# First expert's weights split and block table made in the first layer's last item; third layer's first low parts on VectorE

## The diff under test

The copies and subtractions that split the first expert's weights move from the start of the second block into the last item of the first (the period in which only `e` is there); ScalarE makes the six copies, and GpSimd and VectorE three subtractions each. `high_w` gets a fixed place, which the copies may write once the last item's attention outputs are made. The table of blocks is made on VectorE at the end of the first block. SyncE loads the rows of two turns ahead of the third layer's weights, and GpSimd asks for the second expert's weights once those rows are there. In the third block a gather whose item is known when the program is built reads its row indices where they are stored, without a copy; the gate's low part and the first item's low part are made by VectorE.

```diff
+def first_low(to_engine, g, piece):
+
+    at = place_of(0, piece)
+    return to_engine.tensor_tensor(g["low_w"][:, at], g["first_raw"][:, at.start - FIRST_AT:at.stop - FIRST_AT],
+                                   g["high_w"][:, at].bitcast(F32), ALU.subtract)
...
+        FIRST_ORDER, FIRST_POOL, FIRST_DVE = (0, 2, 1, 3, 4, 5), (0, 2, 4), (1, 3, 5)
...
+            def first_expert_low(pieces):
+                for piece in pieces:
+                    pool.wait_ge(first_high, FIRST_ORDER.index(piece) + 1)
+                    first_low(nc.gpsimd, g, piece).then_inc(first_split, 1)
...
                 work(a, bias_share)
+                if s is None and e is not None:
+                    first_expert_low(FIRST_POOL[:1])
                 work(e, x2_power)
+                if s is None and e is not None:
+                    first_expert_low(FIRST_POOL[1:])
                 work(r, rope_add, 1)
                 work(a, x1_power)
...
+            def first_expert_high():
+
+
+                act.wait_ge(g["first_raw_in"], 16 * (CC + 1))
+                for half in range(HALVES):
+                    act.wait_ge(lo_done[half], done(B - 1))
+                    act.wait_ge(y_ps[half], done(B - 1))
+                for piece in FIRST_ORDER:
+                    at = place_of(0, piece)
+                    nc.scalar.copy(g["high_w"][:, at], g["first_raw"][:, at.start - FIRST_AT:at.stop - FIRST_AT]).then_inc(first_high, 1)
...
                 work(r, conv_high)
+                if s is None and e is not None:
+                    first_expert_high()
                 work(s, peaks_turned, 0)
...
                 work(a, channel_mix)
+                if s is None and e is not None:
+                    first_expert_low(FIRST_DVE[:1])
                 work(e, residual2)
                 work(e, x2_stats)
                 work(r, rotate, 1)
                 if r is None and a is not None:
                     weights_low()
                 work(e, residual3)
+                if s is None and e is not None:
+                    first_expert_low(FIRST_DVE[1:])
...
+            count_i, whole, first, gap, owner, skip, base, owner_i, base_i, up_i, last_i, turns_i = [
...
+            step(nc.vector.scalar_tensor_tensor(count_i[:, :], g["next"][:, :], P - 1.0, g["consts"][:, REGION0:REGION0 + E0],
+                                                ALU.add, ALU.subtract))
...
+            step(nc.vector.tensor_tensor(up_i[:, :], up_i[:, :], last_i[:, :], ALU.add))
...
+    g["high_w"] = nc.alloc_sbuf_tensor_at("high_w", [P, WEIGHTS], F32R, offset=HIGH_AT)
+    g["low_w"] = nc.alloc_sbuf_tensor_at("low_w", [P, WEIGHTS], F32R, offset=g["weights_at"])
...
-            sp.wait_ge(table, BASE_STEPS)
...
             load(0, range(LANES))
+
+            load(1, range(LANES))
             for lane in range(LANES):
-                sp.wait_ge(rows_in[lane], 16)
+                sp.wait_ge(rows_in[lane], 32)
             g["late"]["load"](sp)
-            with sp.Fori(1, turns) as it:
+            with sp.Fori(2, turns) as it:
+                store(it - 2, range(LANES))
                 load(it, range(LANES))
-                store(it - 1, range(LANES))
+            store(turns - 2, range(LANES))
             load(turns, range(rest))
             store(turns - 1, range(LANES))
...
-            pool.wait_ge(table, TABLE_STEPS)
-            for piece in FIRST_POOL:
-                pool.wait_ge(high_made, FIRST_ORDER.index(piece) + 1)
-                low_part(nc.gpsimd, 0, piece).then_inc(split, 1)
+            pool.sem_inc(split, PIECES)
             for lane in range(LANES):
-                pool.wait_ge(rows_in[lane], 16)
+                pool.wait_ge(rows_in[lane], 32)
             fetch(1, ups)
             fetch(1, downs)
...
-            act.wait_ge(g["first_raw_in"], 16 * (CC + 1))
-            for piece in FIRST_ORDER:
-                nc.scalar.copy(high_w[:, place_of(0, piece)], first_raw(piece)).then_inc(high_made, 1)
...
-            step(nc.vector.scalar_tensor_tensor(count_i[:, :], g["next"][:, :], P - 1.0, g["consts"][:, REGION0:REGION0 + E0],
-                                                ALU.add, ALU.subtract))
...
-            for piece in FIRST_DVE:
-                dve.wait_ge(high_made, FIRST_ORDER.index(piece) + 1)
-                low_part(nc.vector, 0, piece).then_inc(first_split, 1)
...
-            pe.wait_ge(table, TABLE_STEPS)
...
-            pe.wait_ge(first_split, len(FIRST_DVE))
...
-                nc.gpsimd.tensor_copy(slot_now[:, :], g["slot"][:, bass.ds(s * CH, CH)]).then_inc(slot_set, 1)
-                pool.wait_ge(slot_set, done(s))
+                if isinstance(s, int):
+                    now = g["slot"][:, s * CH:(s + 1) * CH]
+                    pool.sem_inc(slot_set, 1)
+                else:
+                    now = slot_now
+                    nc.gpsimd.tensor_copy(slot_now[:, :], g["slot"][:, bass.ds(s * CH, CH)]).then_inc(slot_set, 1)
+                    pool.wait_ge(slot_set, done(s))
                 pool.sem_inc(gather_held, 1)
                 for ch in range(CH):
                     nc.gpsimd.indirect_dma_start(out=added[:, ch, :], out_offset=None, in_=d["slots"],
-                                                 in_offset=bass.IndirectOffsetOnAxis(ap=slot_now[:, ch:ch + 1], axis=0)).then_inc(gathered, 16)
+                                                 in_offset=bass.IndirectOffsetOnAxis(ap=now[:, ch:ch + 1], axis=0)).then_inc(gathered, 16)
 
...
             def u_low(s):
+                if isinstance(s, int) and s == 0:
+                    return
                 pool.wait_ge(uT_done, done(s))
...
-            def gate_low():
-                pool.wait_ge(high_made, 2)
-                low_part(gateT_parts, gateT[:, :, :]).then_inc(low_made, 1)
...
             def up_weights():
+                dve.wait_ge(high_made, 2)
+                nc.vector.tensor_tensor(gateT_parts[1][:, :, :], gateT[:, :, :], gateT_parts[0][:, :, :].bitcast(F32), ALU.subtract) \
+                    .then_inc(gate_low, 1)
                 dve.wait_ge(ready, 2)
                 nc.vector.tensor_tensor(up_w[:, :, :, :].rearrange("p c e h -> p (c e) h"),
                                         w["up"][:, :, :, :].rearrange("p c e h -> p (c e) h"),
                                         lnT[:, 0, :, :].rearrange("p c e -> p (c e)").unsqueeze(2).to_broadcast([P, CC * E1, FH]),
                                         ALU.mult).then_inc(weighted, 1)
+
+                dve.wait_ge(uT_done, done(0))
+                nc.vector.tensor_tensor(uT_parts[1][:, :, :], uT[:, :, :], uT_parts[0][:, :, :].bitcast(F32), ALU.subtract) \
+                    .then_inc(uT_low, 1)
 
```

More of the change, by code:

```diff
@@ L86, with place_of @@
 FIRST_AT = DOWN_AT[0]
+HIGH_AT = 71680
+def place_of(e, piece):
+    at = UP_AT[e] + piece * PIECE if piece < UPS else DOWN_AT[e] + (piece - UPS) * PIECE
+    return slice(at, at + PIECE)
+def first_low(to_engine, g, piece):
+    at = place_of(0, piece)
+    return to_engine.tensor_tensor(g["low_w"][:, at], g["first_raw"][:, at.start - FIRST_AT:at.stop - FIRST_AT],
+                                   g["high_w"][:, at].bitcast(F32), ALU.subtract)
 def done(i, n=1, k=0):
@@ L246, in attention_layer @@
         scattered = sem("scattered")
+        table = sem("table")
+        first_high = sem("first_high")
+        first_split = sem("first_split")
+        FIRST_ORDER, FIRST_POOL, FIRST_DVE = (0, 2, 1, 3, 4, 5), (0, 2, 4), (1, 3, 5)
         scatter_held = sem("scatter_held")
@@ L837, in x2_stats, with first_expert_low @@
                 minus_mean(2).then_inc(x2_step, 1)
+            def first_expert_low(pieces):
+                for piece in pieces:
+                    dve.wait_ge(first_high, FIRST_ORDER.index(piece) + 1)
+                    first_low(nc.vector, g, piece).then_inc(first_split, 1)
             def residual3(s):
@@ L905, in _, with step @@
             pipeline(dve, period, scale_first, lambda: dve.wait_ge(loaded, n_loads))
+            count_i, whole, first, gap, owner, skip, base, owner_i, base_i, up_i, last_i, turns_i = [
+                g[n] for n in "count_i whole first gap owner skip base owner_i base_i up_i last_i turns_i".split()]
+            steps = 0
+            def step(ins):
+                nonlocal steps
+                steps += 1
+                ins.then_inc(table, 1)
+                dve.wait_ge(table, steps)
@@ new lines, in _ @@
+            step(nc.vector.scalar_tensor_tensor(count_i[:, :], g["next"][:, :], P - 1.0, g["consts"][:, REGION0:REGION0 + E0],
+                                                ALU.add, ALU.subtract))
+            step(nc.vector.tensor_scalar(count_i[:, :], count_i[:, :], -P, None, ALU.bitwise_and))
+            step(nc.vector.tensor_scalar(whole[:, :], count_i[:, :], float(P), None, ALU.max))
+            nc.vector.tensor_scalar(gap[:, :], whole[:, :], -1.0, float(N), ALU.mult, ALU.add)
```

(71 more changed lines are left out.)

## The computation

```python
expert_idx = jnp.argmax(logits, axis=-1)
...
for e in range(E):
    gv = h @ expert_wv[e]
    gate_raw, value = jnp.split(gv, 2, axis=-1)
    y = gate_raw * jax.nn.sigmoid(gate_raw) * value @ expert_proj[e]
    out = out + jnp.where((expert_idx == e)[..., None], y, 0.0)
```

## The kernel as it stood

| | |
|---|---|
| time, median of 3 runs | 807.5 us (806.51 to 808.0) |
| profiled execution, its own time | 809.92 us |
| its span | 808.0 us |
| TensorE busy in the span | 671.6 us |
| TensorE busy, 360 to 365 us | 0.00 us of 5, granted clock 0.50 |
| TensorE busy, 370 to 375 us | 1.35 us of 5, granted clock 0.50 |
| TensorE busy, 375 to 380 us | 0.00 us of 5, granted clock 0.50 |
| TensorE busy, 385 to 390 us | 5.00 us of 5, granted clock 1.00 |
| TensorE busy, 600 to 605 us | 1.12 us of 5, granted clock 0.50 |

### One profiled run, no edit

One profiled execution on the slowest core, in us unless ns is written; L12 is line 12 of the kernel. 1 busy time (PEld: TensorE's weight loads), 2 busy tenths in 40 slices (PEclk: granted clock), 3 DMA queues, 4 the chain that ended last, 5 costly groups with the idle time before them and its releaser, 6 DMA issues. The chain is left out here.

```text
span 808.0 us, 15050 instructions
## 1 busy us (share of the span) xinstructions
PE 671.6 (83%) x5000; PEld 519.3 (64%) x5001; DVE 503.1 (62%) x1142; ACT 316.5 (39%) x544; POOL 257.5 (32%) x282
## 2 busy tenths in 40 slices
PE   1458999999999988732998999998838899999986
PEld 1346766667676665421787888887727677777764
DVE  3557789888889756227565444445425777777551
ACT  2235756648485564313222222221013443343430
POOL 2241424324242431026580000056045344443210
PEclk9988999999999998655999999999958999999996
DMA  8392101010500000004960000094010011110000
GB/s 213 109 350 81 28 1 40 0 39 13 182 8 7 15 2 14 1 26 125 327 234 19 26 26 26 26 337 124 14 46 14 27 39 39 39 40 26 27 14 13
DMA packets 50823, 55.27 MB, mean 68 GB/s; under 512 B 19264, under 2 KB 46816, under 8 KB 48992
## 3 DMA queue, kind: packets, MB, share of 16 engines
q1 hardware_dynamic: 41184, 30.86, 12.5%
q0 software_dynamic: 7200, 23.07, 8.5%
q10 hardware_dynamic: 2400, 0.84, 0.5%
HBM read 39.30 MB, written 15.47 MB: 68 GB/s over the span
## 5 line engine op out<-in xcount | busy, mean ns | idle before, releaser
L1506 PE MATMUL eps<-high_w,ehT_high 128*128 x152 | 62.6, 412 | 15.8 <-DVE ehT_low L1446 12.7
L1454 DVE TENSOR_TENSOR act_rows<-act_rows,eps 128x512 f32<-128x512 f32 x38 | 26.1, 688 | 78.7 <-PE eps L1508 59.1
L812 DVE TENSOR_REDUCE qs<-ps_att 128x4 fp32r<-128x1024 f32 (+1 forms) x48 | 57.1, 1220 | 16.4 <-PE ps_att L1012 16.4
L1507 PE MATMUL eps<-low_w,ehT_high 128*128 x152 | 61.1, 402 | 0.0
L1508 PE MATMUL eps<-high_w,ehT_low 128*128 x152 | 60.9, 401 | 0.0
L1267 POOL TENSOR_TENSOR low_w<-raw_w,high_w 128x1024 fp32r<-128x1024 f32 x18 | 43.0, 2422 | 30.7 <-DMA raw_w<-in_L_ffn_expert_wv 17.1
L432 POOL TENSOR_TENSOR qk<-rope_a,rope_b 128x512 f32<-128x512 f32 x16 | 23.1, 1441 | 89.2 <-DVE rope_b L802 89.2
L1375 ACT ACTIVATE act_rows<-eps 128x512 f32<-128x512 f32 x38 | 22.8, 600 | 71.2 <-PE eps L1508 71.1
L577 ACT ACTIVATE probs<-ps_att 128x1024 f32<-128x1024 f32 x48 | 47.8, 1028 | 7.2 <-PE ps_att L1034 7.0
L818 DVE RECIPROCAL y_rec<-ps_att 128x256 f32<-128x256 f32 x16 | 28.1, 1757 | 29.0 <-PE ps_att L1060 28.6
L1506 PEld LDWEIGHTS eps<-high_w,ehT_high 128*128 128x128 f32 x152 | 29.3, 193 | 24.8 <-issue 18.3
(11 more groups left out here) (316 smaller groups left out, 1916.8 us busy)
## 6 DMA issues: line engine op xcount, KB each, us to landing
slots<-zeros SPq DMA_DIRECT2D x1, 8576.0 KB, 28.3
high_w<-in_L_ffn_expert_wv POOLq DMA_DIRECT2D x6, 1024.0 KB, 9.2
raw_w<-in_L_ffn_expert_wv POOLq DMA_DIRECT2D x6, 1024.0 KB, 13.3
high_w<-in_L_ffn_expert_proj POOLq DMA_DIRECT2D x3, 1024.0 KB, 6.5
raw_w<-in_L_ffn_expert_proj POOLq DMA_DIRECT2D x3, 1024.0 KB, 8.7
rows<-slots SPq DMA_DIRECT2D x19, 128.0 KB, 2.0
slots<-out_rows SPq DMA_DIRECT2D x19, 128.0 KB, 1.7
ctx_in<-in_ctx SPq DMA_DIRECT2D x8, 256.0 KB, 2.7
```

Source lines behind the costliest of these rows:

```text
L812: nc.vector.tensor_reduce(minus, ps_att[half][:, :, :].rearrange("p b (i k) -> p b i k", k=w), AX.X, ALU.max, negate=True).then_inc(s_max[ ...
L1506: nc.tensor.matmul(to, hT_high[lane][:, cc, :], high_w[:, these], start=cc == 0, stop=False)
L1507: nc.tensor.matmul(to, hT_high[lane][:, cc, :], low_w[:, these], start=False, stop=False)
```

## Measured

The edit saved 0.68% of the run time.

The changed kernel takes 801.62 us (median of 4 runs, 800.76 to 804.06) where the kernel before takes 807.75 beside it (4 runs, 806.51 to 809.09): a ratio of 0.9932, 95% interval 0.9904 to 0.996. In a second measurement it took 802.78 us (6 runs) where the kernel before took 810.05 (15 runs), with a ratio of 0.99 (0.9855 to 0.9945); a sixteenth run of the kernel before, of 1439.57 us, was in a slow state and is left out. The changed kernel is about 6 us faster in the first measurement and 7 in the second, less than the forecast of 8. The profiled execution's span is 801.5 us (before 808.0).

What follows compares the result with a forecast made beforehand. The prediction took the kernel, where the change acts, to be bound by chains of waits, not by one engine. Its terms, -6.6 + 1.7 - 3 = -7.9 us, gave 799.6 us, range 795.8 to 803.8.

Steps and rivals of the forecast that it cites:

- the one it named first: Second layer's start: with table and splits moved away, about 7 us instead of 13.6 to the first product, 6.6 gained.
- The start, forecast at -6.6 us: Second layer's beginning to its first expert product: about 7 us instead of 13.6, since the layer begins with row loads.
- where 2 were allowed: Second layer's start: about 2 us allowed for the semaphores and the address before the row loads.
- where 5.1 were allowed: Second layer's start: 2.5 us to the rows' landing, 0.7 for the transposes, 1.9 for uncontended splits.
- The moved subtraction, forecast at +1.7 us: Last item: GpSimd's subtraction of about 2.4 us before the power delays it, norm, router and last scatter by about 1.7.
- the prediction's own sum: Last item: about 2.5 us to landing plus subtraction of about 2.4, against 3.17 between scatter issue and power: 1.7 delay.
- "Turns should move as a whole": Second layer's turns of experts: they shift as a whole, since TensorE is busy nearly throughout; no size of its own.
- The third layer, forecast at -3 us: Third layer: static gathers without index copies and the first item's low part on VectorE, about 2.5 us earlier; together 3.
- the 1 us that the prediction gave each gather: Third layer: each static gather loses its index copy and the wait behind it, about 1 us.
- its strongest counter-case: Third turn: second expert's weights land late, TensorE waits about 10 us, about 810 us total; chance of slower 0.03.

## Afterwards

### Why the prediction was right in direction and two microseconds too low

The prediction gave 799.6 us within 795.8 to 803.8, a gain of 7.9; the time was 801.62, a gain of 6.1. The main cause of the measured gain is the one it named first: the second layer starts computing earlier, because the table and the first expert's split no longer stand between its start and its first product. From the eighth item's counts to the first finished block it is 34.58 us instead of 40.00, the same within 0.35 us in all six traces with that code. The part of the change in the first two layers alone gives a ratio of 0.9924 (0.9892 to 0.9957) to the kernel before, as the whole change does (0.9932, 0.9904 to 0.996; 0.99, 0.9855 to 0.9945, when measured again). No run moves the table or the split alone, so what each gives by itself is not shown.

**The start, forecast at -6.6 us, is -5.4.** One term was too small and one was missing. From the end of the last scatter's issue the first instructions of the next layer came after 4.33 us before (361.86 to 366.19), and the first row load was issued 7.26 us after it in the changed kernel (364.04 to 371.30): 2.9 us for semaphores and address, an estimate from these two, where 2 were allowed. And between the end of the low part (375.66) and the first product (376.84) lie 1.2 us in which TensorE waits for nothing that the profile shows; its queue reads the block's addresses into registers there. Before, VectorE's work covered all but 0.3 us of that (379.74 to 380.06); the sum had no term for it. Landing, transposes and splits took 4.4 us (371.30 to 375.66) where 5.1 were allowed.

**The moved subtraction, forecast at +1.7 us, is +1.6, in part by luck.** GpSimd ran the subtraction ahead of the power, after a wait for the previous scatter, as said. But that wait was 1.61 us and not 2.5, so by the prediction's own sum the delay would have been 0.8 us (this wait and the subtraction's 2.34 us, less the 3.17 us in which GpSimd stood idle there before). The rest is what the sum did not have. Two of GpSimd's instructions took longer while VectorE made its subtractions: the previous scatter's first issue 1.38 us instead of 1.04, and the product behind the power 0.53 instead of 0.20. And VectorE was held as well: an instruction of 0.17 us took 1.52 and ended at 351.42, the subtraction at 351.40, so that the power started 0.17 us behind the subtraction. With the subtraction behind the power VectorE was held later: a product on 8 columns took 2.19 us, until the last subtraction ended, and the last item became 0.7 us longer than the changed kernel's instead of 1.6 shorter. The Trainium skill, "SBUF — State Buffer", section "Who interferes with whom", says that VectorE and GpSimd share a port pair, which VectorE needs for two inputs in SBUF or in a two-port mode, and that the second to come is blocked until the other's instruction has finished. The trace agrees with that rule: both stretched instructions end within 0.02 us of a subtraction's end.

**"Turns should move as a whole" is the step that failed.** In the profiled execution the lead at the third copy of `out_rows` was 3.8 us; at the fourth it was gone. The third turn's rows were asked for at 407.68, behind the third expert's weights (403.80 to 406), and landed 12.3 us later; TensorE waited 4.0 us for them, and the next down products ran at half clock. When the weights were asked for only after these rows, the rows landed in 2.1 us, the wait was gone and the stretch to the end of the second turn fell from 30.46 to 24.25 us; so the weights in front of the rows made it. In three more traces of the same second layer the rows landed as late, but TensorE waited only 0.1 to 0.6 us for them, as it came later itself: at the second turn's start a cast of VectorE took 1.13 to 1.55 us beside GpSimd's subtractions, where it took 0.29 in the first trace, TensorE was idle for 1.9 to 2.3 us instead of 1.10, and the clock fell there. The stretch was 28.1 to 28.4 us against 27.2 before. So between 1 and 3 us of the lead are given back in the first turns, in one execution by late rows, in the others by a slower start of the second turn. It is not shown that the whole kernel gains what the removed wait gives: its time was 799.77 us, with nearly the same ratio to the kernel before (0.9936, 0.9902 to 0.9971) as the changed kernel's (0.9932).

**The third layer, forecast at -3 us, is nearer to -1, if anything.** The single steps were there: the first item's low part is ready 2.7 us earlier after the first sum, and the second gather follows what precedes it by 0.8 us less. The first gather gained only 0.2 us (from the last block's copy to its issue 5.06 us instead of 5.25), not the 1 us that the prediction gave each gather. The profile seems to show more, -3.8 us, but the same code took 44.8 to 48.7 us there in six traces (mean 46.3; 48.6 and 47.5 in two without the edits), and it grew with the time that the granted clock stood at 0.50 in it (10 us in the shortest, 20 in the longest). Made alone, the edits changed the time from 807.21 to 806.91 us (ratio 0.996 to 1.0015); undone in the changed kernel, they cost 0.8 us by the medians, with intervals that overlap.

**A gain that belongs to one execution.** Between the fourth and the last copy of `out_rows` the profile shows another -2.5 us. Of these 1.7 are the eighth turn, 18.46 us before and 16.79 in the changed kernel, whose clock fell there in the one and not in the other. In four of the five other traces with the changed second layer that turn took 18.4 us again.

**What the sum did not have: the row order.** The prediction priced the new order of loads at nothing, and named as its strongest counter-case weights that come 10 us late in the third turn. No wait of TensorE for weights shows in the changed kernel's waits. But with the old order put back in the changed kernel, the second turn's rows were asked for only at 399.77, 30 us after the first turn's (369.94), TensorE waited 15.4 us for them, and the kernel took 815.9 us where the kernel before took 807.2 (ratio 1.0104, interval 1.008 to 1.0129). In the kernel before, GpSimd's subtractions (until 381.97) kept the second expert's weights out of the queues until the third layer's loads were issued (the last at 380.65); with the subtractions moved away and the old order kept, the kernel became slower.

### What to carry to other kernels

Work that stands in front of a stage may also be what holds back that stage's bulk loads: when it is moved away, put the small loads of the next turns ahead of the bulk by hand, and look for the first turn whose rows are then behind it. A wait that falls away at a stage's start is worth what is left of it some turns later, not at the start. In a trace of one execution, compare stretches of unchanged code first: here they differ by 2.6 us (the last stretch) and 3.4 us (up to the seventh counts) between executions, as much as half of the change.

### What the runs showed of the hardware that was not expected

- SyncE's loads were issued more slowly while another queue's weights were under way. One load of 2 KB took 1.43 us to issue before and 10.34 us in the changed kernel, where the second expert's weights had been asked for from 378.51 on; the whole string of third-layer loads took 7.5 and 26 us:

```profile
377.23 1.43 SPq L2218 DMA_DIRECT2D up_raw_b<-in_L_ffn_b  x1
```

```profile
386.09 10.34 SPq L2251 DMA_DIRECT2D up_raw_b<-in_L_ffn_b  x1
```

- An instruction of VectorE on a few columns took until the end of the subtraction that GpSimd was at: 0.17 us became 1.52 and 2.19 us. A cast of 0.29 us became 1.13 to 1.55 us, depending on when GpSimd's subtraction ended.
- The granted clock fell or stayed in code that is the same and nearly as busy. After 2.37 us of idle TensorE in the eighth turn of the kernel before, the window from 550 to 555 us has 0.66; after 2.18 us in the changed kernel it has 1.00. In the changed kernel's second trace it fell there after 2.08 us, and in the kernel with all of GpSimd's subtractions behind the power it stayed after 2.33. The last stretch, of the same code, took 161.3 to 161.5 us in three traces and 163.8 to 163.9 in five.
